# Three graph-attention layers: dense source-by-destination pairs, or gathered rows of sorted edges with scans and a merge of block boundaries

### What does this kernel compute?

```python
def gat_conv(x, W, att_src, att_dst, bias, src, dst, heads, out_ch, concat):
    n = x.shape[0]
    xh = (x @ W).reshape(n, heads, out_ch)
    a_s = jnp.einsum('nhc,hc->nh', xh, att_src)
    a_d = jnp.einsum('nhc,hc->nh', xh, att_dst)
    e = a_s[src] + a_d[dst]
    e = jnp.where(e > 0, e, NEG_SLOPE * e)
    m = jax.ops.segment_max(e, dst, num_segments=n)
    e = jnp.exp(e - m[dst])
    denom = jax.ops.segment_sum(e, dst, num_segments=n)
    alpha = e / (denom[dst] + 1e-16)
    msg = xh[src] * alpha[:, :, None]
    out = jax.ops.segment_sum(msg, dst, num_segments=n)
...
h = jax.nn.elu(gat_conv(x, W0, as0, ad0, b0, src, dst, 4, 64, True))
h = jax.nn.elu(gat_conv(h, W1, as1, ad1, b1, src, dst, 4, 64, True))
return gat_conv(h, W2, as2, ad2, b2, src, dst, 1, 256, False)
```

### What does the change do?

The three layers take the list of windows that block 2 sorted. `sort_segments` makes, once, masks of where a run of equal destinations continues inside a block of 128 edges, and the flags of runs that cross a block. In each layer `attention_rows` also stores the values and source scores as rows of 260 (or 257) numbers in a table. `attend_edges` gathers a row per edge, gets the destination's scores for 16 windows at a time by 16 small matmuls (`expand`), turns the logits so that edges lie along the row, and takes maxima and sums of runs by scans. It multiplies the rows by their weights (`weigh`), sums each window with a one-hot matmul, and adds the result to its owner (`add`). The first and the last run of each window go by a second matmul with two outputs to a table of boundaries, and `merge_bounds` joins these. The dense functions stay for the router of the last feed-forward layer, which is not touched. The diff, cut:

```diff
-        self.a = sb("nodes_a", [P, TILES, D])
+        self.a_flat = sb("nodes_a", [P, TILES * (D + 4)])
+        self.a = self.a_flat[:, 0:TILES * D].rearrange("p (t d) -> p t d", d=D)
...
-def attend(nc, st, stage, att, table, mask, weight, att_src, att_dst, finish):
+def attend_dense(nc, st, stage, att, table, mask, weight, att_src, att_dst, finish):
     with ExitStack() as ctx:
...
-def layer3_gnn(nc, st, d, table, mask):
-    norm_nodes(nc, st, "l3_norm", st.x, st.a, True)
-    for n in range(2):
-        att = Attention(st, 4, D // 4)
-        attend(nc, st, f"l3_{n}", att, table, mask, d[f"L3_gnn_W{n}"], d[f"L3_gnn_as{n}"], d[f"L3_gnn_ad{n}"],
-               Averaged(att, st.a, d[f"L3_gnn_b{n}"]))
-        elu_nodes(nc, st, f"l3_{n}elu")
-        transpose_nodes(nc, st, f"l3_{n}turn", st.a)
-    att = Attention(st, 1, D)
-    attend(nc, st, "l3_2", att, table, mask, d["L3_gnn_W2"], d["L3_gnn_as2"], d["L3_gnn_ad2"],
-           Averaged(att, st.x, d["L3_gnn_b2"], add=True))
...
+def sort_segments(nc, st, stage, lst, seg, by_kind):
...
+                low = field(1, 1)
+                link(nc.vector.tensor_scalar(real[:, :, :], low, float(P), None, ALU.is_lt))
+                for k, other in ((0, key[0]), (1, key[2])):
+                    link(nc.vector.tensor_tensor(same[k][:, :, :], key[1][:, :, :], other[:, :, :], ALU.is_equal))
+                    link(nc.vector.tensor_tensor(same[k][:, :, :], same[k][:, :, :], real[:, :, :], ALU.mult))
+                for q in range(QUARTERS):
+                    link.mark(nc.vector.tensor_tensor_scan(head[:, q, :], same[0][:, q, :], same[0][:, q, :], 1.0, ALU.mult, ALU.min))
+                    link.mark(nc.vector.tensor_tensor_scan(tail[:, q, back], same[1][:, q, back], same[1][:, q, back], 1.0, ALU.mult, ALU.min))
...
+                nc.vector.tensor_scalar(masks[:, :, 0, :], masks[:, :, 2, :], -FAR, FAR, ALU.mult, ALU.add).then_inc(masked, 2)
+                nc.vector.tensor_scalar(masks[:, :, 1, :], masks[:, :, 3, :], -FAR, FAR, ALU.mult, ALU.add).then_inc(masked, 2)
+                nc.vector.tensor_scalar(masks[:, :, 4, :], same[0][:, :, :], FAR, None, ALU.mult).then_inc(masked, 1)
...
+def attention_rows(nc, st, stage, att, weight, att_src, att_dst):
...
+                table = att.table.rearrange("(t p) c -> p t c", p=P)
+                for t in range(0, TILES, 5):
+                    sp.wait_ge(kept, t + 5)
+                    sp.dma_start(table[:, t:t + 5, :], att.rows[:, t:t + 5, :]).then_inc(stored, 16)
...
+def attend_edges(nc, st, stage, lst, seg, att):
+
+    H, F, ROW, HW, NB = att.heads, att.heads * att.width, att.row, att.lanes, att.batches
+    W = lst.windows
+    G = W // GROUP
+    RING = 40
+    HELD = TILES * D // 2 // ROW // GROUP * GROUP * 2 if ROW > 64 else RING
+    HELD = min(HELD, RING)
...
+                for w in range(W):
+                    if w >= RING:
+                        pool.wait_ge(weighed, (w - RING) // GROUP + 1)
+                    pool.indirect_dma_start(out=slots(w, 1).rearrange("p o c -> p (o c)"), out_offset=None, in_=att.table,
+                                            in_offset=bass.IndirectOffsetOnAxis(ap=lst.source[:, w:w + 1], axis=0)).then_inc(gathered[w // GROUP % RUNS], 16)
...
+                def expand(b):
+                    pe.wait_ge(turned_ready, 2 * b + windows(b) * 2 // BATCH)
+                    if b:
+                        pe.wait_ge(logit_ready, 2 * b)
+                    for k in range(windows(b)):
+                        w = b * BATCH + k
+                        owner = pe.value_load(lst.owner[0:1, w:w + 1], min_val=0, max_val=TILES - 1)
+                        last = nc.tensor.matmul(near_at[:, k * 2 * H:(k + 1) * 2 * H], turned_low[:, k, :],
+                                                att.near[:, bass.ds(owner, 1), :].rearrange("p o c -> p (o c)"), start=True, stop=True)
+                    last.then_inc(near_ready, 1)
+
+                def turn_in(b):
+                    pe.wait_ge(logit_ready, 2 * (b + 1))
+                    if b:
+                        pe.wait_ge(shifted, 2 * b)
+                    for n in range(2):
+                        last = nc.tensor.transpose(turned[:, n, :], logit[:, n, :, :].rearrange("p h w -> p (h w)"), st.ident[:, :])
+                    last.then_inc(turned_in, 1)
+
+                def turn_out(b):
+                    pe.wait_ge(shared, b + 1)
+                    if b:
+                        pe.wait_ge(shares_ready, b)
+                    for n in range(2):
+                        last = nc.tensor.transpose(returned[:, n, :], share[:, n, :], st.ident[0:HW, 0:HW])
+                    last.then_inc(turned_out, 1)
+
+                expand(0)
+                turn_in(0)
+                turn_out(0)
+                for g in range(G):
+                    b, i = divmod(g, BATCH // GROUP)
+                    if i == 0 and b + 1 < NB:
+                        expand(b + 1)
+                    pe.wait_ge(hot_ready, g + 1)
+                    pe.wait_ge(weighed, g + 1)
+                    pe.wait_ge(selves, g + 1)
+                    for k in range(GROUP):
+                        w = g * GROUP + k
+                        if w >= 3:
+                            pe.wait_ge(added, w - 2)
+                        nc.tensor.matmul(sums[:, w % 3, 0:ROW], hot[:, g % 2, k, 0:P], term[:, g % 2, k, :], start=True, stop=True).then_inc(summed, 1)
+                        if w >= 2:
+                            pe.wait_ge(part_kept, w - 1)
+                        nc.tensor.matmul(parts[:, w % 2, 0:ROW], hot[:, g % 2, k, P:P + 2], term[:, g % 2, k, :], start=True, stop=True).then_inc(parted, 1)
+                    if i == 0 and b + 1 < NB:
+                        turn_in(b + 1)
+                    if i == 3 and b + 1 < NB:
+                        turn_out(b + 1)
...
+                    for k in range(GROUP):
+                        w = g * GROUP + k
+                        act.wait_ge(parted, w + 1)
+                        nc.scalar.copy(bound[:, g % 2, k, :], parts[:, w % 2, 0:ROW]).then_inc(part_kept, 1)
...
+                def logits(b):
+                    n = windows(b)
+                    near = near_at[:, 0:n * 2 * H].rearrange("p (w s h) -> p s h w", s=2, h=H)
...
+                    nc.vector.scalar_tensor_tensor(out=logit[:, :, :, :].rearrange("p s h w -> p (s h w)"), in0=logit[:, :, :, :].rearrange("p s h w -> p (s h w)"),
+                                                   scalar=SLOPE, in1=logit[:, :, :, :].rearrange("p s h w -> p (s h w)"),
+                                                   op0=ALU.mult, op1=ALU.max).then_inc(logit_ready, 2)
+
+                def maxima(b):
...
+                    link(nc.vector.tensor_tensor(own[:, :], turned[:, 1, :], m[:, 4, :], ALU.add))
+                    link(nc.vector.tensor_tensor(top[:, :], turned[:, 0, :], own[:, :], ALU.max))
+                    link.mark(nc.vector.tensor_tensor_scan(ahead[:, :], m[:, 0, :], top[:, :], FAR, ALU.add, ALU.max))
+                    link(nc.vector.tensor_tensor_scan(behind[:, back], m[:, 1, back], top[:, back], FAR, ALU.add, ALU.max))
+                    link(nc.vector.tensor_tensor(most[:, :], ahead[:, :], behind[:, :], ALU.max))
+                    nc.vector.tensor_tensor(weight[:, 0, :], turned[:, 0, :], most[:, :], ALU.subtract).then_inc(shifted, 1)
+                    nc.vector.tensor_tensor(weight[:, 1, :], own[:, :], most[:, :], ALU.subtract).then_inc(shifted, 1)
+
+                def totals(b):
...
+                    link(nc.vector.tensor_tensor(total[:, :], weight[:, 0, :], weight[:, 1, :], ALU.add))
+                    link.mark(nc.vector.tensor_tensor_scan(ahead[:, :], m[:, 2, :], total[:, :], 0.0, ALU.mult, ALU.add))
+                    link(nc.vector.tensor_tensor_scan(behind[:, back], m[:, 3, back], total[:, back], 0.0, ALU.mult, ALU.add))
+                    link(nc.vector.tensor_tensor(den[:, :], ahead[:, :], behind[:, :], ALU.add))
+                    link(nc.vector.tensor_tensor(den[:, :], den[:, :], total[:, :], ALU.subtract))
+                    link(nc.vector.tensor_scalar(inverse[:, :], den[:, :], 1e-16, None, ALU.add))
+                    link(nc.vector.reciprocal(inverse[:, :], inverse[:, :]))
+
+                def split(b):
...
+                def weigh(g):
+                    b, i = divmod(g, BATCH // GROUP)
+                    if g >= 2:
+                        dve.wait_ge(parted, (g - 1) * GROUP)
+                    nc.vector.tensor_tensor(hot[:, g % 2, :, :], iota[:, :].unsqueeze(1).to_broadcast([P, GROUP, P + 2]),
+                                            seg.target[:, g * GROUP:(g + 1) * GROUP].unsqueeze(2).to_broadcast([P, GROUP, P + 2]), ALU.is_equal).then_inc(hot_ready, 1)
+                    dve.wait_ge(shares_ready, b + 1)
+                    heads = lambda a: a.rearrange("p w (h e) -> p w h e", h=H)
```

(198 more changed lines are left out.)

375 lines of the change are left out of this document (351 added, 24 removed).

### What did one profiled run look like?

The page is one execution under the profiler, slowest core; times in us unless marked ns, Lnnn a source line. Parts: engine busy times, 40 slices in busy tenths (PEclk is TensorE's granted clock), DMA queues, the critical chain, the costliest instruction groups (busy, mean ns, idle before and its releaser), DMA issues. The chain is left out here.

```text
span 13227.1 us, 120299 instructions
## 1 busy us (share of the span) xinstructions
PE 8254.8 (62%) x30001; PEld 5192.9 (39%) x30001; DVE 7996.2 (60%) x18687; ACT 3662.7 (28%) x7804; POOL 4104.1 (31%) x3463
## 2 busy tenths in 40 slices
PE   0355545682959696888636699247715775607758
PEld 0233334352849575764315566112211232301127
DVE  0566666693321421254566631899989988899952
ACT  0011100031002001201000013059907983309951
POOL 0688888365025103401737600000000003300025
PEclk9999999996959786899766689679958987859978
DMA  9222222111517662504423300111111114211126
GB/s 383 29 0 0 0 0 0 5 38 26 172 53 235 169 170 96 180 10 189 128 71 95 85 10 10 47 49 51 42 54 49 50 38 127 73 53 51 52 90 201
DMA packets 770351, 1051.98 MB, mean 80 GB/s; under 512 B 249147, under 2 KB 565045, under 8 KB 759018
## 3 DMA queue, kind: packets, MB, share of 16 engines
q1 hardware_dynamic: 482514, 697.13, 16.6%
q0 software_dynamic: 287440, 350.13, 12.1%
HBM read 772.97 MB, written 273.99 MB: 79 GB/s over the span
## 5 line engine op out<-in xcount | busy, mean ns | idle before, releaser
L771 POOL DMA_INDIRECT edge_counts<-build_merged,build_cell x672 | 1048.2, 1560 | 217.3 <-issue 156.7
L1839 POOL COPY l_2s_total<-l_2s_e 128x512 f32<-128x512 f32 (+1 forms) x7 | 4.3, 620 | 3339.6 <-DVE l_2s_e L1910 3339.6
L358 POOL IOTA f_gate_ranks<- 128x8 int32 (+2 forms) x4 | 0.6, 138 | 2632.7 <-SPq L346 1264.9
L799 PE MATMUL build_sums<-build_addend,build_same 128*128 128x2 f32 x1344 | 394.3, 363 | 506.0 <-DVE build_same L874 506.0
L1820 PE MATMUL l_0s_acc<-l_0s_e,nodes_b 128*65 128x512 f32 (+1 forms) x1400 | 621.4, 579 | 136.9 <-DVE l_0s_e L1910 118.1
L1820 PE MATMUL l_1s_acc<-l_1s_e,nodes_b 128*65 128x512 f32 (+1 forms) x1400 | 622.0, 579 | 135.9 <-DVE l_1s_e L1910 116.9
L771 POOL DMA_INDIRECT edge_weights<-build_merged,build_cell x416 | 651.7, 1567 | 133.9 <-issue 129.3
L2991 PEld LDWEIGHTS f_experts_pre<-_experts_rows_transposed,f_experts_w_first 128*128 128x128 f32 x2880 | 685.8, 328 | 12.6 <-issue 6.6
L1820 PE MATMUL f3as_acc<-f3as_e,nodes_b 128*5 128x512 f32 (+1 forms) x1400 | 597.1, 558 | 146.4 <-DVE f3as_e L1910 127.4
L2991 PE MATMUL f_experts_pre<-_experts_rows_transposed,f_experts_w_first 128*128 128x128 f32 x2880 | 683.3, 392 | 6.4 <-DMA f_experts_b_first<-in_L_ffn_b,f_experts_index_first 6.4
L792 PE MATMUL build_keyrow<-identity,build_keycol 128*128 128x128 f32 x672 | 317.8, 473 | 582.0 <-DVE build_keycol L860 579.5
(11 more groups left out here) (650 smaller groups left out, 21107.4 us busy)
## 6 DMA issues: line engine op xcount, KB each, us to landing
edge_counts<-clear_fill SPq DMA_DIRECT2D x20, 4002.5 KB, 88.7
edge_weights<-clear_fill SPq DMA_DIRECT2D x10, 4002.5 KB, 91.5
l_sum_block_in<-edge_counts SPq DMA_DIRECT2D x25, 1600.0 KB, 8.3
edge_mask<-l_sum_block_out SPq DMA_DIRECT2D x50, 800.0 KB, 6.6
l_sum_masked_in<-edge_counts SPq DMA_DIRECT2D x25, 1600.0 KB
l_sum_block_in<-edge_weights SPq DMA_DIRECT2D x25, 1600.0 KB, 15.1
l_0s_count_in<-edge_counts SPq DMA_DIRECT2D x150, 256.0 KB, 2.6
l_1s_count_in<-edge_counts SPq DMA_DIRECT2D x150, 256.0 KB, 2.6
```

Of the source, the lines that this page charges most:

```text
L771: pool.indirect_dma_start(out=table, out_offset=bass.IndirectOffsetOnAxis(ap=cell[g][:, k, n:n + 1], axis=0), in_=merged[g][:, k, n:n + 1] ...
L799: nc.tensor.matmul(sums[g][:, 0:2], same[g][:, k, :], addend[:, k, :], start=True, stop=True).then_inc(sum_ready[g], 1)
```

### What were the times without the change?

| | |
|---|---|
| median of 3 runs | 13251.08 us (13244.81 to 13257.82) |
| profiled execution, its span | 13228.65 us, 13227.1 us |
| busy: TensorE, VectorE, ScalarE, GpSimd | 8254.8, 7996.2, 3662.7, 4104.1 us |
| granted TensorE clock, mean | 0.847 |

### Did it help?

New time over old: 1.0853, so slower.

The kernel after the change takes 14380.0 us (median, 14377.01 to 14385.14), against 13251.08 us before: a ratio of 1.0853, 95% interval 1.0839 to 1.0867. The profiled span grew from 13227.1 to 14375.3 us, by 1148.2. Everything behind the changed layers is as before, only later: the values of the router's attention begin at 11497.8 us in the trace of before and at 12644.4 us after, 1146.6 us later. Of this, 6.9 us had come up ahead of the changed layers: the norm at their head begins at 8299.67 us before and at 8306.54 us after.

A forecast was written before the change was run, and what follows sets the result against it. Bound by stages run one after the other: three passes of 945 us, 3 x 140 for merges, 60 for masks, 45 for storing tables, minus 2975 removed, about +385. Forecast 13620 us, 8 in 10 between 13250 and 14050; slower 0.80.

The forecast's parts named there:

- What the change removes: Dense maxima and sums of the three layers: two four-head pairs and the one-head pair, some 2975 us, all on the path.
- The gathers are a floor and the pass lies above it: In each layer's new pass, 440 gathers at 1.35 us each set a floor of 595 us; the pass lies above.
- The length of the pass, 945 us: Each layer's walk over the windows: 34 us per batch of 16 windows, 27.5 batches, 945 us.
- batches of 34 us: In the new pass, 16 windows take 6.8 us for each of three groups and 14 for the fourth.
- the term that was mis-sized most: Expansion in the new pass: about 0.5 us per small matmul, 16 per batch (8 us), ahead of a group's matmuls.
- the three groups without an expansion: Three of a batch's four groups of windows in the new pass, put at 6.8 us each.
- the first group: The batch's group with the expansion, called the fourth in the forecast: 14 us, 8 of them for the 16 expansions.
- the way to the other side: TensorE hides its part at full clock; VectorE's 6.3 us per group paces: 735 us per layer, 12860 us; faster 0.17.
- the 1.0 to 1.2 that were counted: TensorE's two 260-column matmuls per window, sums and boundary rows: 1.0 to 1.2 us the pair as the clock rises.
- A group is weighed only after the adds of the one before: In the new pass VectorE's weighing and TensorE's matmuls don't overlap fully, so TensorE idles for 1.9 us.
- The number of heads hardly changes this, so the one-head layer loses most: The new pass takes about 945 us in each layer; the one-head layer's dense sums took only 462, its maxima about 95.
- The small terms: Added beside the passes: 3 x 140 us for the merges, 60 for the masks, 45 for storing the tables.

### Why was the prediction wrong?

The prediction said slower, 13620 us within 13250 to 14050; the kernel took 14380.0. The direction held, and so did the outline of the mechanism; the size didn't: +369 us was forecast against 13251, +1129 came. The cause of the outcome is that a pass (one walk of `attend_edges` over the 440 windows) takes about 1245 us whatever the number of heads, and the three passes replace a dense form of 1210, 1207 and 559 us. With 334 us for the three merges and 44 for the masks, a pass may last at most about (2976 - 334 - 44)/3 = 866 us for the change to come out even. With the one-head layer alone back in the dense form the kernel took 13567.01 us, 813 less. With the same work, but the 16 small matmuls of the expansion (`expand`) spread over a batch's groups and started one batch earlier, it took 13597.41 us, 783 less, which is still 344 above the 13253.78 us of the kernel before on the same chip. Neither by itself undoes the loss; both together were not run.

- What the change removes (2975 us was said): right. The traces give 365 + 845 + 365 + 842 + 97 + 462, or 2976; all of it was on the path, as said. What paced the four-head sums was misread: the prediction named ScalarE and TensorE, but in the 845 us ScalarE was busy for 816, VectorE for 786 and TensorE for 650. The sum doesn't depend on it.
- "The gathers are a floor and the pass lies above it": right, though the floor itself was put too high (1.35 us per gather). GpSimd's 440 gathers are busy for 424 of 1247 us, 0.96 us each with 0.24 us of "issue", and mostly wait for VectorE to free a slot.
- The length of the pass, 945 us: the step that failed, 300 us short in each layer, 900 in all. It was put together from batches of 34 us (27.5 of them); a batch measures 44.4 us, and about 46 us of start-up ahead of the first summing matmul (8408 to 8454 us) were not counted. The last batches are shorter, as no further batch is prepared beside them.
- Of the 10 us per batch, 4 are the expansion, the term that was mis-sized most: 16 matmuls at 0.5 us were expected, and they run 0.77 us apart, 12.1 us in all. The 0.5 was an estimate from the small size of the matmul. What holds the engine is the load of a register ahead of each: with a fixed tile and no load they ran 0.26 us apart and the kernel took 13808.53 us; with the load kept and its value unused they ran 0.66 us apart and the kernel took 14344.09 us. The Trainium skill gives a `tensor_load` a floor of about 600 ns (DMA: Bandwidth & Descriptors, section on latency and other measured facts). The load's own duration stands in no trace here; starts 0.66 us apart with a load between them leave room for it, and what the load adds per matmul is 0.40 us, the number to use for such a block. The trace of before had a hint of it: in block 2's first pass two matmuls of the same kind, with 256 columns, start 0.87 us apart with 0.18 us of "issue" between them:

```profile
6409.99 0.69 PE L2266 MATMUL l_scores_spread<-nodes_b,l_scores_turned_low 128*128 x2 [0.21 <-issue]
6410.86 0.69 PE L2266 MATMUL l_scores_spread<-nodes_b,l_scores_turned_low 128*128 x2 [0.18 <-issue]
```

- Another 3 us are the three groups without an expansion, 20.4 us expected and 23.7 measured; TensorE's waits ahead of them were 1.55, 2.41 and 3.04 us, 7.0 together, where 5.7 were counted. The rest lies in the first group, 8.6 us beside the expansion where 6 were counted: 2.4 us until the unpacking is done, which the sum left out (its 1.5 us per batch stood only in the way to the other side, and 6 is even less than the 6.8 of the other groups), and 6.2 us for the matmuls of four windows. At full clock the pair of 260-column matmuls and its hand-overs took 1.16 us per window, at the lower clock 2.1; the 1.0 to 1.2 that were counted hold at full clock alone.
- "A group is weighed only after the adds of the one before": right as a mechanism, and of some weight. Weighing one group ahead gave 14078.87 us, 301 less.
- "The number of heads hardly changes this, so the one-head layer loses most": right, 1247, 1249 and 1238 us, and 791 of 1148 us lost in the third layer.
- The small terms were too high and hid a little of the miss: merges of 111 us for 140, masks of 44 for 60, and the stores of the tables, taken as 45 us, end nearly with the values (the pass begins 4 us behind them).
- The way to the other side, a pass of 735 us paced by VectorE, was far off: VectorE is busy for 589 of 1247 us. Even with the expansion spread out the pass took 997 us.

### What carries over to other kernels?

When dense work is exchanged for work by gathered windows, price one window of the new loop with everything serial in it (matmuls whose address needs a register load, hand-overs through PSUM), times the number of windows, and hold that against the cheapest layer it replaces: a loop whose price is by the window gains nothing where there is one head. Look at the longest block that one engine runs while the others wait; here the same instructions, spread into the waits and started a batch earlier, gave 783 us. Before cutting an engine's own work, ask what its clock does then: with the boundary matmuls cut to 8 columns, their busy time in a pass fell from 304 to 87 us, and the pass got 33 us shorter.

### What did the runs show of the hardware?

- In a block of small matmuls, a register load ahead of each costs TensorE 0.40 us, and the address formed from it 0.11 us: starts 0.77, 0.66 and 0.26 us apart with load and address, with the load alone, and with neither. At 0.77 us it didn't matter whether the matmul was busy for 0.38 us or 0.59. Right behind a group's long matmuls the first three came within 0.88 us, loads and addresses included.
- With the boundary matmul cut from 260 columns to 8, the granted clock from the first summing matmul of a pass to its last (1167 us) fell from 0.80 to 0.52, close to the lower of the two levels (1.2 of 2.4 GHz), and the pass got only 33 us shorter. With the expansion spread, TensorE's idle time there fell from 342 to 170 us and the clock rose to 0.88. The Trainium skill says of this clock that "the default state is throttled, and activity releases the throttle" (TensorE: Matmul & The Clock Gate, Part 1); by that rule, these two runs agree in direction. Two others don't: with the weighing one group ahead TensorE was idle for 237 us, not 342, at a clock of 0.77, and with the load kept and its value unused it was idle in a pass for 310 us, not 369, and the clock fell from 0.79 to 0.76. Why is open.
- At 0.52 TensorE still counts as busy for 829 of 1167 us, the same share as 858 of 1200 us at 0.80: a high busy share says nothing of the clock, and the two have to be read together.
